# Three constant matmuls on TensorE in front of two waits of every tile, in a fused transformer block

### Which function is being tuned?

```python
x = x + xattn(layernorm(x), ctx)        # scores -> sparsemax -> @ v -> @ Wo
x = x + attn(layernorm(x))              # window of 7, softmax, latent k and v
x = x + ffn(layernorm(x))               # router, top 2 of 8 experts, up, gelu, down

def sparsemax(x):                       # weights are clip(x - tau, 0)
    ...
    return jnp.clip(x - tau, 0.0)
```

### What does the change do?

A new helper, `occupied`, waits until the bank of the step's first fill is free and then runs three fp32 matmuls of the identity with 512 columns of a weight, both of them constant, into that bank. It is called ahead of the wait for `clip` in `weights0` (bank 4, `t0`) and ahead of the wait for `weights2` in `turn2` (bank 4, `u0`). Nothing reads the products, and the transposes that follow overwrite them.

```diff
+BUSY = 3
...
+        def occupied(pe, name, t):
+            wait_free(pe, name, t)
+            for _ in range(BUSY):
+                mm(ps(name)[:, :], ident[:, :], wqkv[:, 0, 0:512], start=True, stop=True)
+
         def pe_back(pe, step, t, i):
...
                 b = int(step[-1])
+                if b == 0:
+                    occupied(pe, "t0", t)
                 pe.wait_ge(*due("clip", t, b + 1))
...
             if step == "turn2":
+                occupied(pe, "u0", t)
                 pe.wait_ge(*due("weights2", t))
```

### What did one profiled run look like?

How to read it: one execution, slowest core, us unless ns; L and a number is a source line. 1 busy time by engine, 2 the same in 40 slices (tenths; PEclk the granted TensorE clock), 3 DMA queues, 4 the chain that set the end, 5 groups by cost and what they waited for, 6 DMA issues and landing times.

```text
span 720.3 us, 12809 instructions
## 1 busy us (share of the span) xinstructions
PE 499.2 (69%) x4092; PEld 422.2 (59%) x4093; DVE 405.5 (56%) x1541; ACT 359.2 (50%) x1145; POOL 169.7 (24%) x299
## 2 busy tenths in 40 slices
PE   2736387588599488688588676475617999979930
PEld 1424365467477376476475565365517999979930
DVE  1465868878887887887976976755340111101113
ACT  0379478679569569578568676521111123201100
POOL 3300512321420511511511501202450010000035
PEclk9866698697687588689579688587557999999975
DMA  7100510100100100595000000000120445270114
GB/s 235 34 4 1 204 69 0 38 2 0 38 1 1 39 2 1 195 347 189 0 2 2 0 3 1 1 2 0 45 73 30 161 152 219 85 258 29 45 49 141
DMA packets 32733, 48.60 MB, mean 67 GB/s; under 512 B 3744, under 2 KB 25248, under 8 KB 32672
## 3 DMA queue, kind: packets, MB, share of 16 engines
q1 hardware_dynamic: 23904, 24.28, 10.3%
q0 software_dynamic: 5888, 20.97, 8.4%
q10 hardware_dynamic: 2880, 2.62, 1.2%
HBM read 29.65 MB, written 18.22 MB: 66 GB/s over the span
## 4 chain that ended last, share of the span: by engine, by line
PE 41%; DVE 17%; POOL 15%; issue 11%; ACT 10%; DMA 3%; DVEq 1%; SPq 1%; POOLq 0%; ACTq 0%
PE bank L1045 10%; PE bank L1055 9%; ACT junk L581 6%; PE bank L406 5%; POOL guess L812 4%; PE bank L460 3%; PE bank L393 3%; DVE st_scores L694 3%; DVE scores L794 2%; DVE junk L707 2%; PE bank L323 2%; POOL scores L1159 2%; POOL e L835 2%; POOL a L840 2%; ACT aT L524 2%
## 5 line engine op out<-in xcount | busy, mean ns | idle before, releaser
L581 ACT ACTIVATE junk<-scores,u_it 128x256 bf16<-128x256 f32 x440 | 216.9, 501 | 36.9 <-POOL u_it L816 34.0
L707 DVE SCALAR_TENSOR_TENSOR junk<-scores,u_it,zeros 128x256 bf16<-128x256 f32 x200 | 93.6, 517 | 3.1 <-POOL u_it L816 1.8
L581 ACT ACTIVATION_READ_ACCUMULATOR junk<-scores,u_it 128x1 f32 x440 | 85.5, 194 | 0.0
L1045 PE MATMUL bank<-xn1T,wup 128*128 128x128 f32 x608 | 75.3, 285 | 5.6 <-issue 5.6
L1045 PEld LDWEIGHTS bank<-xn1T,wup 128*128 128x128 f32 x608 | 74.9, 201 | 7.2 <-issue 6.3
L1061 ACT ACTIVATE scores<-bank 128x512 f32<-128x512 f32 x38 | 22.7, 597 | 110.6 <-PE bank L1045 110.6
L1055 PE MATMUL bank<-wdn,scores 128*128 128x256 f32 x304 | 68.8, 379 | 0.0
L460 PE MATMUL bank<-ident,a 128*64 128x128 f32 x128 | 28.4, 415 | 50.7 <-POOL a L840 50.7
L1055 PEld LDWEIGHTS bank<-wdn,scores 128*128 128x128 f32 x304 | 56.3, 190 | 6.9
L393 PE MATMUL bank<-ident,scores 128*128 128x128 f32 x256 | 46.2, 365 | 17.1 <-DVE scores L794 17.1
L393 PEld LDWEIGHTS bank<-ident,scores 128*128 128x128 f32 x256 | 44.2, 197 | 18.6 <-DVE scores L794 18.5
(11 more groups left out here) (149 smaller groups left out, 930.3 us busy)
## 6 DMA issues: line engine op xcount, KB each, us to landing
wup<-in_upT POOLq DMA_DIRECT2D x8, 1024.0 KB, 5.3
wdn<-in_downT POOLq DMA_DIRECT2D x8, 1024.0 KB, 7.9
lists<-zeros SPq DMA_DIRECT2D x1, 8192.0 KB, 27.4
ctxT<-in_ctxT SPq DMA_DIRECT2D x8, 512.0 KB, 3.4
results<-zeros SPq DMA_DIRECT2D x1, 3968.0 KB, 38.4
xn<-lists SPq DMA_DIRECT2D x20, 128.0 KB, 2.1
results<-xn ACTq DMA_DIRECT2D x20, 128.0 KB, 1.9
xin<-in_x SPq DMA_DIRECT2D x8, 128.0 KB, 2.1
```

Of the source, the lines that this page charges most:

```text
L581: last = act.activation(junk[:, b, j, :], s_sb[i][:, b, j, :], ACT.Relu, bias=u_it[:, it, b, j:j + 1], accum_out=f_it[:, it, b, j:j + 1])
L707: last = dve.scalar_tensor_tensor(out=junk[:, b, j, :], in0=s_sb[i][:, b, j, :], scalar=u_it[:, it, b, j:j + 1], in1=zeros[:, :], op0=ALU. ...
L1045: last = mm(bank[f // 4][:, (f % 4) * P:(f % 4 + 1) * P], wup[i][:, kk, f * P:(f + 1) * P], xeT[:, kk, :], start=(kk == 0), stop=(kk == KC ...
```

### How long did it take before?

| what | before |
|---|---|
| time, median of 3 runs | 722.79 us |
| the profiled execution's own time | 721.96 us |
| its span | 720.3 us |
| granted TensorE clock, mean | 0.79 |
| TensorE matmul busy | 499.2 us (69%) |
| VectorE busy | 405.5 us (56%) |
| ScalarE busy | 359.2 us (50%) |
| GpSimd busy | 169.7 us (24%) |
| chain that ended last | PE 41%, DVE 17%, POOL 15%, issue 11%, ACT 10% |

### What did the forecast say?

It took the chain that ended last, with TensorE's answers to the two waits on it, as the bound: `turn2` about 0, `weights0` 8 x 0.7 = 5.6 us lost, perhaps a microsecond absorbed, giving 727.5 us, range 720 to 734.

### Did it help?

Change in run time: +1.1%.

| what | before | after |
|---|---|---|
| time, median | 723.19 us (4 runs, 722.43 to 724.74) | 731.02 us (4 runs, 730.40 to 731.84) |
| ratio, with its 95% interval | | 1.0106 (1.0085 to 1.0128) |
| span of the profiled execution | 720.3 us | 729.9 us |
| granted TensorE clock, mean | 0.79 | 0.82 |

The account below looks back on a forecast made before the run.

Parts of the forecast that it names:

- the overrun of the three constant matmuls: At `weights0`: the filler outlasts idle time of 1.00 to 1.68 us by 1.0 to 1.7 us, up to 4.4 at half clock.
- the filler in front of the wait for GpSimd's weights (`turn2`) gains nothing: At `turn2`: filler fits 7.73 us idle, about 5 us stay idle behind it, clock down again; gain about 0.
- the clock would be up behind the filler at `weights0`: At `weights0`: clock mostly up behind the filler, so the first 12 transposes save 1.2 to 1.4 us of 2.83.
- The split into warm and cold passes: At `weights0`: passes that begin warm come out near zero, passes that begin cold lose 1.3 to 2.4 us.
- the forecast's own bound of 4.4 us: At `weights0`: the most by which the filler would overrun the idle time at the lower clock.
- the mean over the tiles: At `weights0`: a mean loss of about 0.7 us in each of eight tiles, on the chain, 5.6 us in all.
- a microsecond absorbed elsewhere: Outside the two waits: perhaps a microsecond of the 5.6 us loss would be absorbed.

### Why was the prediction right?

It said 727.5 us, with a range of 720 to 734 us, slower, because of the filler in front of `weights0`. The kernel took 731.02 us against 723.19, 7.8 us (1.1%) slower. The direction and the mechanism were right; the loss that was forecast, 4.7 us, was too small.

**The main cause** is the overrun of the three constant matmuls in front of the wait for `clip`. The idle time there was 0.7 to 2.0 us, the filler took 2.84 us in three passes and 4.14 to 5.49 us in four, and the 16 transposes that turn the sparsemax weights (`weights0`), which are on the chain that ended last, started 15.6 us later in sum over seven passes. The raised clock gave 9.4 us of it back. Runs show it: with this filler alone the kernel took 729.22 us against 723.51 (1.0078, 1.0051 to 1.0106); with the other filler alone 723.43 us (0.9998, 0.9984 to 1.0012); with one matmul here instead of three, which fits the idle time once the clock is up, 714.29 us: no loss is left.

**That the filler in front of the wait for GpSimd's weights (`turn2`) gains nothing** was right, and for the reason given: the clock would be down again before the wait ends. In seven tiles of eight it lies in idle time of 6 to 9 us that GpSimd's normalising sets, 3.5 to 6.8 us of idle time stay behind it, and the clock was 0.50 again when `turn2` began. Its transposes took 3.57 to 3.59 us in five of the seven passes and 3.19 us in two, against 3.35 to 3.60 us before.

**That the clock would be up behind the filler at `weights0`** was right: the first 12 transposes took 1.32 us instead of 2.83, 1.5 us saved where 1.2 to 1.4 was forecast, and `attend` began 1.35 us sooner behind them in nearly every pass. That this comes from the clock and not from something else in the change is shown by the same filler on 32 rows instead of 128: the engine was as busy, the clock stayed at 0.50 or fell to it under the filler, the 12 transposes took 2.77 us, and the kernel took 747.6 us (one run).

**The split into warm and cold passes** was right. Passes whose filler began at the full clock were forecast near zero, with an overrun of 1.0 to 1.7 us. They had that overrun (0.99, 1.00 and 1.69 us), got 1.35 to 1.40 us back, and came out 0.5 to 0.9 us ahead, in part because `turn2` and `attend2` in front of them took 0.1 to 1.2 us less. Passes whose filler began at the lower clock (cold) were forecast to lose 1.3 to 2.4 us; three lost 1.7 to 2.0. The fourth lost 4.3: its filler stayed at the lower clock to the end (5.49 us), which cost 2.84 us after what was given back, and the clock fell again under the next step (`attend`), which cost 1.44 us more. The overrun there, 3.28 us, lies within the forecast's own bound of 4.4 us; the 1.44 us were in no term.

**The mis-sized term** is the mean over the tiles. It was put at 0.7 us and not worked out from a number of cold passes; four of seven passes were cold, and the seven give 7.65 / 7 = 1.1 us; the first tile, where 7.3 us were idle in front of `weights0` and the filler took 5.47, lost nothing by it. Nor was a microsecond absorbed elsewhere: from the first `turn2` to the end of the last pass the kernel lost 7.2 of these 7.65 us. How many passes would be cold can't be read from the kernel before: `attend2`, behind which the filler starts, was at the full clock in four passes there and in three after, not the same ones.

**A term was left out.** The sum treated all `turn2` steps alike, but in the last tile the weights are there when TensorE comes from the ranking of the experts' rows, so nothing is idle and three matmuls (5.24 us) stand on the chain that ended last. It came out even by luck: `turn2` 3.59 to 2.25 us, `attend2` 1.96 to 1.21 and `proj` 2.05 to 1.10 are 3.0 us less in sum. Most of the rest was hidden: before, the router's norm waited for GpSimd, which was issuing scatters. The trace of the kernel before shows it (start, length, engine, line, operation, idle before and releaser):

```profile
520.50 0.42 DVE L677 TENSOR_TENSOR x<-bank,x1b 128x256 f32<-128x256 f32 x1 [7.36 <-PE bank L323]
...
522.80 0.96 POOL L1151 DMA_INDIRECT lists<-x_all,list_slot  x1 [0.30 <-issue]
523.83 0.19 POOL L300 TENSOR_SCALAR ve<-mv 128x1 f32<-128x1 f32 x1
```

The statistics were ready at 521.72 us and GpSimd took them up at 523.83, 2.1 us later; after the change it did so 0.2 us after they were ready. From the start of that `turn2` to the router's turn of the tile the kernel after needs 4.7 us less (9.33 us against 14.06), against a start that is 4.8 us later.

**A part of the difference between the two traces isn't the change's.** In the head of the kernel, before the first constant matmul, the projection of the keys (eight records, the same instructions) took 4.16 us in the one trace and 5.57 in the other, and the first weights are turned 2.07 us later. Here both executions show a granted clock of 1.00, so the reason stays open. It isn't the filler: in the kernel with the filler at `weights0` alone the same projection took 4.41 us on the timeline, 4.35 before, and the first weights were turned at 85.25 us, 85.41 before. By the ratio of the runs the change costs 6 to 9 us, which holds the 7.7 us of the seven passes.

**What stays open.** The two fillers alone cost 5.7 and 0 us, both together 7.8 us. The intervals overlap, so the 2 us may be scatter. That the filler at `turn2` makes more of the others begin cold isn't what the traces show: four of seven began cold with both fillers, five with the one at `weights0` alone. The trace of the latter has one piece, from `attend` to `turn2` of the sixth pass, that is 2.8 us shorter than in the kernel with both (32.91 us against 35.71), as two steps there run faster (3.97 us instead of 5.23, and 3.04 instead of 4.68); why they do in some kernels and not in others stays open.

### What carries over to other kernels?

Work that only keeps TensorE's clock up must end before the wait that it fills, by its length at the lower clock if the engine can come there cold; measure the idle time in front of each such wait, on the instruction that follows, and size the filler to the shortest. Three matmuls in 0.7 to 2.0 us of idle time, with three more in front of another wait, lost 7.8 us; one matmul in the first of the two places alone gained 9.2 us. That one is also too long when it begins cold (2.07 us) and then came 1.1 us late, but it did so in one pass of seven: the shorter filler kept the clock up from pass to pass. The filler that ended 3.4 to 5.3 us before the work that it was meant for was harmless and useless (723.43 us against 723.51); and the last pass of a pipeline has other idle times than the middle ones, so look at it by itself.

### What did the runs show of the hardware that had not been expected?

- One constant matmul of 1.13 us was enough to carry the full clock over a gap: with it, `attend2` in front and 0.59 to 0.93 us of idle time behind, the clock was 1.00 under the transposes in six passes. Before the change, behind an `attend2` at the full clock and 1.68 to 2.00 us of idle time, it was 0.50 at the start of the same transposes in all four such passes. One of them (end of `attend2`, then the transposes; length, busy time of each engine, clock, DMA share, GB/s):

```profile
306.00:307.00 1.00, 0.94 (x64) 0.78 (x54) 0.31 (x2) 1.00 (x5) 0.00 (x0) 1.00 1.06 367
...
308.90:310.00 1.10, 1.06 (x5) 1.06 (x6) 1.00 (x8) 0.00 (x0) 0.00 (x0) 0.50 1.05 351
```

- TensorE can be busy without the clock rising, and the clock can even fall. In the kernel with the 32-row filler it stayed at 0.50 over 10.8 us of `attend2`, matmuls on 32 rows and transposes on 128, and in three passes it fell from 1.00 under `attend2` to 0.50 within about 2 us of the start of the 32-row matmuls, while in the kernel after a filler on 128 rows, begun at 0.50 at 372.78 us, had the full clock from 376 us on.
- The clock can fall in the middle of dense work: behind the 5.49 us of cold filler and a stretch at 1.00 that held 2.01 us of idle time, it was 0.61 and 0.54 in two stretches of `attend`, which took 5.87 us instead of 4.43. The one pass with a filler of 5.48 us in the kernel with the filler at `weights0` alone shows the same: `attend` took 5.85 us there.
- Between runs of one kernel the pattern of warm and cold passes differs: with the filler at `weights0` alone six runs lie between 726.95 and 731.50 us. The Trainium skill ("TensorE: Matmul & The Clock Gate", Part 1) says that the chip's look at the engine's activity isn't tied to the start of the kernel, so that the change of clock falls elsewhere from run to run. The spread agrees with that and doesn't prove it.
